# Route stage of a graph-attention and expert kernel: smaller last groups, slots one turn later, another way to load b1, first tokens asked for by ScalarE

**Profile.** One profiled execution on the slowest core, in us unless ns is written; L12 is line 12 of the kernel. 1 busy time (PEld: TensorE's weight loads), 2 busy tenths in 40 slices (PEclk: granted clock), 3 DMA queues, 4 the chain that ended last, 5 costly groups with the idle time before them and its releaser, 6 DMA issues. The chain is left out here.

```text
span 786.8 us, 14138 instructions
## 1 busy us (share of the span) xinstructions
PE 682.5 (87%) x4131; PEld 478.5 (61%) x4133; DVE 562.4 (71%) x1356; ACT 356.3 (45%) x1241; POOL 416.7 (53%) x405
## 2 busy tenths in 40 slices
PE   3948888999999999989999999895637999999890
PEld 2835555777777877767777777663423555555440
DVE  5679787989798988877989898858863333433324
ACT  0424454666666666656666666664211111111100
POOL 1467777777777777777777775013440111121110
PEclk9979999999999999999999999995557999999996
DMA  5356846454554645454546453009994999999986
GB/s 135 103 133 173 228 115 173 113 162 130 150 152 130 165 124 161 121 159 115 163 129 159 124 154 77 1 5 324 412 402 138 315 356 365 367 367 370 371 319 209
DMA packets 75002, 154.81 MB, mean 197 GB/s; under 512 B 25581, under 2 KB 38333, under 8 KB 74896
## 3 DMA queue, kind: packets, MB, share of 16 engines
q1 hardware_dynamic: 55168, 101.98, 39.0%
q0 software_dynamic: 18384, 51.06, 23.5%
q10 hardware_dynamic: 1376, 0.85, 0.6%
HBM read 138.76 MB, written 15.39 MB: 196 GB/s over the span
## 5 line engine op out<-in xcount | busy, mean ns | idle before, releaser
L129 POOL DMA_INDIRECT G<-xl_tab,srcI x324 | 348.8, 1076 | 107.8 <-issue 96.0
L694 PE MATMUL psE<-G,ident 128*128 128x264 f32 x648 | 201.0, 392 | 9.0 <-DMA G<-xl_tab,srcI 8.7
L781 ACT ACTIVATE L<-psE 128x264 f32<-128x264 f32 x324 | 126.8, 391 | 180.5 <-PE psE L694 179.6
L705 PE MATMUL agg<-msg,M 128*128 128x256 f32 x648 | 186.1, 387 | 3.0 <-DVE agg L879 1.6
L691 PE MATMUL psE<-xr,MT 128*128 x972 | 165.9, 279 | 0.0
L803 ACT ACTIVATE msg<-G,A 128x64 f32<-128x64 f32 x432 | 136.4, 353 | 1.5 <-PE agg L705 1.2
L705 PEld LDWEIGHTS agg<-msg,M 128*128 128x128 f32 x648 | 118.2, 191 | 24.0 <-issue 7.0
L852 DVE TENSOR_TENSOR L<-L,attb 128x792 f32<-128x792 f32 x108 | 105.2, 974 | 27.2 <-ACT M L782 26.9
L1564 POOL DMA_INDIRECT yk_d<-Y,row x33 | 31.7, 962 | 150.0 <-DVE Y L1710 143.5
L694 PEld LDWEIGHTS psE<-G,ident 128*128 128x128 f32 x648 | 99.4, 192 | 16.7 <-DMA G<-xl_tab,srcI 12.1
L691 PEld LDWEIGHTS psE<-xr,MT 128*128 128x128 bf16 x972 | 83.5, 98 | 41.9 <-issue 2.1
(11 more groups left out here) (287 smaller groups left out, 711.2 us busy)
## 6 DMA issues: line engine op xcount, KB each, us to landing
w<-in_L_ffn_W SPq DMA_DIRECT2D x120, 512.0 KB, 15.2
relb<-rel_d SPq DMA_DIRECT2D x36, 288.0 KB
G<-xl_tab,srcI POOLq DMA_INDIRECT x324
tabs<-tab_d SPq DMA_DIRECT2D x48, 98.2 KB
X<-xs_d SPq DMA_DIRECT2D x66, 64.5 KB, 13.2
xn<-in_L_ffn_W SPq DMA_DIRECT2D x6, 512.0 KB, 14.8
h_in<-in_L_ffn_W SPq DMA_DIRECT2D x6, 512.0 KB, 15.2
xs_d<-zslot SPq DMA_DIRECT2D x8, 322.5 KB
```

The lines of the kernel that those rows point to most:

```text
L129: nc.gpsimd.indirect_dma_start(out=G[:, g % RG, u * DX:(u + 1) * DX], out_offset=None, in_=xl_tab, in_offset=bass.IndirectOffsetOnAxis(ap= ...
L694: nc.tensor.matmul(psE[:, e, 0:DX], ident[:, :], G[:, s % RG, u * DX:(u + 1) * DX], start=False, stop=True).then_inc(expanded, 1)
L705: last = nc.tensor.matmul(agg[:, bass.ds(w * D, D)], M[:, s % RM, u * P:(u + 1) * P], msg[:, s % RA, u * D:(u + 1) * D], start=False, stop ...
L781: nc.scalar.activation(L[s % RL][:, u * DX:(u + 1) * DX], psE[:, e, 0:DX], ACT.Relu)
```

**Starting point.**

- median of 3 runs: 787.45 us (785.25 to 789.45)
- the profiled execution, own time: 788.51 us
- its span, first to last instruction: 786.8 us
- mean granted TensorE clock: 0.936 of full speed
- busy share PE, DVE, ACT, POOL: 87%, 71%, 45%, 53%
- DMA moved: 154.81 MB, mean 197 GB/s
- route stage and start of the expert stage: about 527 to 596 us

**Reference program.**

```python
h = jax.nn.elu(out) + x                    # out: aggregated messages + bias
h = (h - mu) * rsqrt(var + 1e-05) * gamma + beta
x = x + h                                  # then layernorm(x) = xf
logits = xf @ Wr + br
topk_logits, topk_idx = jax.lax.top_k(logits, 2)
gates = jax.nn.softmax(topk_logits, axis=1)
for e in range(64):
    h = jax.nn.relu(xf @ W1[e] + b1[e])
    y = h @ W2[e] + b2[e]
    out = out + combine[:, e:e + 1] * y
```

**Patch.** The route stage works in six groups of 2, 2, 2, 2, 1 and 1 tiles instead of five pairs. `place` moves one turn later and ahead of `add_first_norm`. The router's bias goes in by one matmul per group ahead of the turns. Group 0 takes its relu and sum on VectorE, without ScalarE's relu and GpSimd. Epsilon is added inside ScalarE's root. The constants move from the start of VectorE's list to turn 1. `b1` is loaded as it lies (64 rows of 2 KB), turned by TensorE into PSUM and copied by VectorE into `b1T`. The count of experts with too many tokens is made by shifting an integer instead of comparing with 19 limits. ScalarE asks for the tokens of passes 0 to 3 once all scatters have landed. The last sum waits for each tile by itself.

```diff
...
-    PAIRS = NW // 2
+    GROUPS = ((0, 2), (2, 2), (4, 2), (6, 2), (8, 1), (9, 1))
+    NG = len(GROUPS)
...
-            sp.dma_start(b1T[:, :, :], b1.rearrange("e (p m) -> p e m", m=HC)).then_inc(rw_in, 16)
+            sp.dma_start(b1s[:, :], b1).then_inc(rw_in, 16)
...
-            sp.wait_ge(lifted, PAIRS)
+            sp.wait_ge(lifted, NG)
...
+            for i in range(NG):
+                act.wait_ge(z_set, GROUPS[i][0] // 2 + 1)
+                of = agg[:, GROUPS[i][0] * D:sum(GROUPS[i]) * D].rearrange("p (w f) -> p w f", f=D)
+                if i > 0:
+                    nc.scalar.activation(rz[:, these(i), 0:D], of, ACT.Relu).then_inc(relu_set, 1)
+                nc.scalar.activation(ez[:, these(i), :], of, ACT.Exp).then_inc(expz, 1)
...
+                nc.scalar.activation(std[:, r, these(i)], mv[:, r, these(i), 1], ACT.Sqrt, bias=eps[:, 0:1]).then_inc(rooted[r], 1)
...
+            for i in range(1, NG):
+                g.wait_ge(relu_set, i)
+                G.tensor_tensor(rz[:, these(i), 0:D], rz[:, these(i), 0:D], xn[:, these(i), :], ALU.add).then_inc(lifted, 1)
+
+            for i in range(NG):
+                g.wait_ge(slots, i + 1)
+                for w in tiles(i):
+                    n = P if w < NW - 1 else NREM
+                    for k in range(TOPK):
+                        G.indirect_dma_start(out=xs_d, out_offset=bass.IndirectOffsetOnAxis(ap=slot[0:n, k, w:w + 1], axis=0),
+                                             in_=h_in[0:n, w, :], in_offset=None).then_inc(moved, 16)
...
             pe.wait_ge(rw_in, 64)
+            for m in range(HC):
+                last = nc.tensor.transpose(psT[:, 0, m * NE:(m + 1) * NE], b1s[:, m::HC], ident[0:NE, 0:NE])
+            last.then_inc(b1_ps, 1)
             pe.wait_ge(consts, 4)
-            pe.wait_ge(expz, PAIRS)
+            pe.wait_ge(expz, NG)
+            pe.wait_ge(lifted, NG)
             for bank in range(2):
                 nc.tensor.matmul(psK[:, bank, :], nil[:, 0:P], nil[:, :], start=True, stop=False, skip_group_check=True)
+            pe.wait_ge(b1_set, 1)
...
-                    nc.tensor.matmul(psL[:, w, :], one[:, :], Rbb[:, :], start=True, stop=False)
...
+            def router_bias(i):
+
+                n = GROUPS[i][1]
+                nc.tensor.matmul(psL[:, these(i), :], one[:, :], Rbb[:, :].unsqueeze(1).broadcast_to([1, n, NE]), start=True, stop=False)
+
+            for i in range(NG):
+                router_bias(i)
                 turn(i)
                 logits(i)
                 rank(i)
...
+            def turn_b1():
+
+                dve.wait_ge(b1_ps, 1)
+                V.tensor_copy(b1T[:, :, :], psT[:, 0, 0:HC * NE].rearrange("p (m e) -> p e m", m=HC)).then_inc(b1_set, 1)
+                dve.wait_ge(b1_set, 1)
...
+                if i == 0:
+                    ins = V.scalar_tensor_tensor(out=rz[:, these(0), 0:D], in0=agg[:, 0:2 * D].rearrange("p (w f) -> p w f", f=D), scalar=0.0,
+                                                 in1=xn[:, these(0), :], op0=ALU.max, op1=ALU.add)
+                    c(ins)
+                    dve.wait_ge(dv, c.n)
+                    dve.sem_inc(lifted, 1)
+                else:
+                    dve.wait_ge(lifted, i + 1)
...
-            for t in range(PAIRS + 2):
-                if t < PAIRS:
+            V.memset(eps[:, :], LN_EPS)
+            for t in range(NG + 3):
+                if t < NG:
                     lift(t)
-                if 1 <= t <= PAIRS:
+                if t == 1:
+                    constants()
+                    turn_b1()
+                if 0 <= t - 3 < NG:
+                    place(t - 3)
+                if 1 <= t <= NG:
                     add_first_norm(t - 1)
-                if t >= 2:
+                if 0 <= t - 2 < NG:
                     choose(t - 2)
-                if 1 <= t <= PAIRS:
+                if 1 <= t <= NG:
                     second_norm(t - 1)
-                if t >= 2:
-                    place(t - 2)
...
-            c.then(V.tensor_tensor(over[:, :, :], cnt[:, :].unsqueeze(2).broadcast_to([P, NE, MORE]),
-                                   fulls[:, :].unsqueeze(1).broadcast_to([P, NE, MORE]), ALU.is_gt))
-            c.then(V.tensor_reduce(more[:, :], over[:, :, :], AX_X, ALU.add))
+            c.then(V.tensor_scalar(cnti[:, :], cnt[:, :], float(CAP - 1), None, ALU.add))
+            c.then(V.tensor_scalar(cnti[:, :], cnti[:, :], 6, None, ALU.logical_shift_right))
+            c.then(V.tensor_scalar(more[:, :], cnti[:, :], -1.0, 0.0, ALU.add, ALU.max))
...
-            for i in range(4):
-                load_tokens(i)
...
-                dve.wait_ge(fetched[w // 2], 32)
+                dve.wait_ge(x_in[w], fetched(w))
...
+            act.wait_ge(moved, 16 * TOPK * NW)
+            for i in range(4):
+                for h in range(2):
+                    act.dma_start(X[i % XR][part(h), :], xs_d[bass.ds(expert(i, h) * SR, CAP), :]).then_inc(x_in[i % XR], 16)
             act.wait_ge(dv_route, tabled)
...
```

More of the change, by code:

```diff
@@ L1122, in route_phase, with tiles, these, spot @@
             sem, ("lg_ps", "picked", "ranked", "shifted_r", "expd_r", "slots", "ov_set", "ov_ps"))
+        b1_ps, b1_set = sem("b1_ps"), sem("b1_set")
         at = {}
-        def pair(i):
-            return slice(2 * i, 2 * i + 2)
+        def tiles(i):
+            return range(GROUPS[i][0], sum(GROUPS[i]))
+        def these(i):
+            return slice(GROUPS[i][0], sum(GROUPS[i]))
+        def spot(i):
+            return slice(2 * (i % 2), 2 * (i % 2) + GROUPS[i][1])
         @block.sync
@@ L1205, in _ @@
             pe.wait_ge(consts, 1)
-            for i in range(PAIRS):
+            for i in range(NW // 2):
                 nc.tensor.matmul(agg[:, 2 * i * D:(2 * i + 2) * D], one[:, :], bg[0:1, 0, :].unsqueeze(1).broadcast_to([1, 2, D]),
@@ L1225, in logits @@
             def logits(i):
-                for w in (2 * i, 2 * i + 1):
-                    nc.tensor.matmul(psL[:, w, :], one[:, :], Rbb[:, :], start=True, stop=False)
+                for w in tiles(i):
                     pe.wait_ge(hT_sb, w + 1)
                     for c in range(KC):
-                        last = nc.tensor.matmul(psL[:, w, :], hT[:, w, c * P:(c + 1) * P], Rws[:, c, :], start=False, stop=(c == KC - 1))
+                        last = nc.tensor.matmul(psL[:, w, :], hT[:, w, c * P:(c + 1) * P], Rws[:, c, :], start=False,
+                                         stop=(c == KC - 1 and w == tiles(i)[-1]))
                 last.then_inc(lg_ps, 1)
@@ L1280, in variances @@
-                dve.wait_ge(dv, c.n)
-                V.tensor_scalar(vare[:, r, pair(i)], mv[:, r, pair(i), 1], LN_EPS, None, ALU.add).then_inc(vard[r], 1)
+                for w in tiles(i):
+                    dve.wait_ge(dv, first + w - at + 1)
+                    last = V.bn_aggr(mv[:, r, w, :], stats[:, r, w, :])
+                last.then_inc(vard[r], 1)
             def inverse_roots(r, i):
                 dve.wait_ge(rooted[r], i + 1)
-                c.then(V.reciprocal(rstd[:, r, pair(i)], std[:, r, pair(i)]))
+                c.then(V.reciprocal(rstd[:, r, these(i)], std[:, r, these(i)]))
@@ L1293, in lift @@
+                c.then(V.scalar_tensor_tensor(out=z[:, these(i), :], in0=ez[:, these(i), :], scalar=1.0, in1=rz[:, these(i), 0:D],
                                               op0=ALU.min, op1=ALU.add))
```

109 lines of the change are left out of this document (43 added, 66 removed).

**Predicted.** Later of two bounds decides: TensorE's start plus work (757.8) or refill stream's start plus bytes, 9.4 us sooner (758.5). With 0.8 at the end, -10.2: span 786.8 to 776.6, median 777.3 us, range 773.0 to 783.0.

**Outcome.** Faster: a run takes 1.0% less time than it did.

| | before | after |
|---|---|---|
| median | 789.12 us (20 runs) | 780.24 us (20 runs) |
| ratio after/before | | 0.990 (95% interval 0.9878 to 0.9923) |
| the profiled execution, own time | 788.51 us | 778.76 us |
| its span | 786.8 us | 777.0 us |
| mean granted TensorE clock | 0.936 | 0.935 |

The kernel is faster by 1.0%, some 7.9 us of 789.12 (6.1 to 9.6 by the interval). The forecast was 777.3 us within 773.0 to 783.0, a gain of 10.2. The two medians lie 8.9 us apart; the ratio is of the fast runs alone and leaves out two slow ones of after (788.52 and 790.73).

What follows compares the result with a forecast made beforehand.

Steps and rivals of the forecast that it cites:

- Part 1, b1: Load of b1 as 64 rows: SP's 4.50 us stall goes, early weights end 4.5 to 5 us sooner; alone buys nothing.
- the next term: The route stage's gain: scatters issued and landed 4.1 us sooner, which early weights on the shared engines could otherwise delay.
- Part 2, route stage: VectorE's route list: start +1.4 us, last slots at 580.4 instead of 581.95, last scatter and landing 4.1 us sooner.
- The operation that collided: First group's VectorE operation, 1.57 us, to be replaced by two without GpSimd's sum; taken as 0.5 us sooner.
- the credit to the single tiles: End of route stage: two scatters instead of four follow the last slots, the last 1.6 us behind instead of 4.15.
- Part 3, first tokens: Behind the scatters: ScalarE's eight issues save SP 5.3 us; first expert matmul at landing + 5.5 instead of + 4.8, +0.7.
- SP's own loads: Two weights and twelve token loads overlapping ScalarE's first-token loads: 0 to 2 us more, counted as nothing.
- rival (b): Front's gain taken back by loaded queues: first matmul at landing + 16.1, 787.2 us, no change; chance 0.08.
- the stream's bound: Last row write set by the refill's start plus its bytes: refill asked for 9.4 us sooner, 767.87 to 758.5.
- Rival (a): Weight refill starts no sooner than the stage does: only 4.1 us moves, gain 4.9, 782.6 us; chance 0.13.
- (c): Expert passes: TensorE stays at 1.2 GHz as tokens come in bits, about 4.6 us more per pass, 804 us; chance 0.04.
- Part 4, the end: Last sum waits for each tile instead of pairs: between 0 and 0.92 us saved, 0.8 taken.

Runs made afterwards that it cites:

- the table of five cases: Changed kernel's loads reordered; beside ScalarE's token loads nothing, SP's tokens, weights, both, or SP asking all: first matmul 5.7, 5.9, 7.6, 8.4 to 10.0, 4.7 us behind landing.
- the kernel with its tokens first: Changed kernel; SP asks for tokens of passes 0, 1, 4 to 9, then weights, ScalarE for 2 and 3; pass 16's values read late: 777.15 us, ratio 0.9889.

**Why the prediction was right, and where not.**

The time came out 2.9 us above the forecast and inside the range, with the sign as given. Of the 2.9, 1.7 is the median of before, 789.12 here and 787.45 in the prediction. The way to the number was only half right: TensorE's start lost 4.2 us more against the landing than was forecast, and a landing 1.05 sooner than forecast gave back a part. That the time lies in the range all the same is in part luck: the 6.7 us of waits for weights went though TensorE's start hardly moved, and with a start that doesn't move at all the prediction's own figures give 787.45 - 6.7 - 0.8 = 779.95.

**Part 1, b1.** The effect is as told: no stall, no slow stretch, DMA full from 531. The prediction gave it no value of its own. The old load in its place cost 1.4 to 2.0 us in one profile, which the timed runs neither show nor exclude: it keeps the early weights on the engines past the scatters' landing, and the tokens run into them (landing + 10.5). In that sense "what keeps the next term from being lost" fits, though of the landing itself only 0.8 us was lost.

**Part 2, route stage.** The landing was to come 4.1 us sooner and came 5.15. The start moved by +0.67, not +1.4: a smaller loss than taken, within the bounds (0.3 to 2.5), though `halves` among the nine constants took 0.77 alone. The operation that collided is not gone but moved: the first group's took 0.69 us, the second group's now 1.58. The last slots came 2.7 sooner, not 1.55: 0.7 of the difference is that start, the rest lies in the turns behind it. The step that failed is the credit to the single tiles ("with one tile there are two, 1.6 us behind"): the arithmetic on GpSimd was exact (1.6 from the end of the last slots to the last scatter's issue, 577.63 to 579.22), but the same kernel with pairs has its last slots 2.5 us sooner, so by one profile the single tiles cost on VectorE what they save behind it. The gain belongs to the slots one turn later, the bias ahead of the turn and the missing GpSimd step of group 0 together; they were not told apart. The landing of 5.69 (5.57 taken) held.

**Part 3, first tokens.** The step that failed is "SP's own loads ... 0 to 2 us more, I take nothing, as the eight issues cover it". Alone on the engines the eight issues do give landing + 5.7, as forecast; with SP's megabyte and its token loads beside them the first matmul came at + 9.7. So TensorE's start moved by -0.23 where -3.4 was forecast (-4.1 + 0.7). This is rival (b)'s mechanism at less than half its price (4.9 us over the 4.8 of before, where (b) had 11.3); I had set the forecast and (b) as either-or, and a value between was the likely one. Its own "against" contained a part of the number: a megabyte, under 3 us, and the weights alone cost 1.9 at the matmul and 2.6 on the load.
The rule of the Trainium skill (DMA: Bandwidth & Descriptors, Issuing engines are not separate DMA queues), that all queues share the 16 engines and interleave there, is what the table of five cases shows, with 0.2, 1.9 and 2.7 to 4.3 us. The prediction used it to count no more than the issue time as a gain, and did not draw the other half: what is saved on SP's queue is at once spent on loads that compete.

**The refill and the bounds.** The refill was forecast 9.4 us sooner and came 10.9 sooner, with the waits for weights gone. The prediction had the stream's bound as the later, by 0.7 (758.5 against 757.8). In fact the stream's fell below, and TensorE's, which had hardly moved from 761.2, set the end: 761.2 - 0.2 - 1.6 (the earlier start of the stage) = 759.4, and the trace has 759.39. The gain up to the last row write is therefore 6.9 where 9.4 was forecast, 2.5 too little, and it is the 6.7 us of waits that the prediction took out of the earlier trace rows and little besides. Rival (a) is refuted by the refill's start, (c) by the clock: the second run of eight matmuls took 1.87 us, as in the earlier trace rows, and the granted clock was 0.69 from 597 to 598 and 1.00 from 598 on.

**Part 4, the end.** Forecast 0.8, the end shrank by 1.0; the finer waits alone gave 0.3 in the one pair of profiles that tells them apart. The size was right for the whole of the end; its reason is not shown.

**Sum.** Forecast 10.2 in the span; after taking off the 1.6 us of an earlier stage start, 8.2 were there, 7.9 by the ratio.

**What to carry to other kernels.**

Write down both bounds of such a kernel, the engine's start plus its work and the stream's start plus its bytes, and after each edit ask which is the later: here a gain on one was worth only the 6.7 us to the other. Moving asks to a second queue saves the asker's time and makes both queues' loads meet, so the order among them has to be given anew: what is needed first first on either queue, bulk loads behind all of it. The profiles with this order have the earliest ends, 2.1 to 2.9 us before after's; the timed runs of the two that have them do not tell them from after. Smaller last groups shorten what hangs behind the last one and lengthen the list before it; price both.

**What the runs showed of the hardware.**

- Loads of two queues meet. ScalarE's fourth load of 64.5 KB took 2.3 us with nothing beside it, 2.57 with SP's token loads, 4.9 with a megabyte of weights on SP's queue, and 5.81 to 7.35 with the megabyte and SP's token loads: more than the two losses added. The weights alone cost about the time of their own bytes.
- Token loads cost the engines more time than their bytes: with ScalarE's and SP's under way the engines moved 215 to 246 GB/s at a share of 1.10 to 1.15 (590 to 594), against 378 while the weights passed (587) and 418 at the end of the scatters (584). In the stream nine of them in 20 us instead of six went with 317 GB/s instead of 368.
- A load of 128 KB in 16-byte pieces held the next instruction of its queue for 4.50 us (4.50 and 4.60 in two other profiles), with DMA at 39 GB/s and a share of 1.36; as 64 rows of 2 KB, 0.60.
- TensorE's clock rose at different points: the second first layer took 1.87 us in after, 2.04 in the kernel with five pairs, which has the same loads, and 2.23 in the kernel with its tokens first, though TensorE began there 3.9 us sooner (its granted clock was 0.50 to 596 and 0.82 in the microsecond from there). Why was not tried.
- The stage before, unchanged, ended up to 9 us apart between executions. In a kernel like this, profiles are compared from the start of the stage.
